# Cross-attention on 8 cores: where context products stand among the last steps, and where two engines branch

## The chip, the cores and the metric

One Trainium2 chip, 8 cores. Each core computes one of the 8 batch elements with the same program; nothing passes between cores. The metric is the device time in microseconds (us) of the slowest core, as a median of several runs; lower is better.

## The reference

```python
# per batch element: x and ctx are 512 x 256, 16 heads of 16 features
Q, K, V = x @ Wq.T + bq, ctx @ Wk.T + bk, ctx @ Wv.T + bv      # split into heads
attn = softmax(Q K^T / sqrt(16))                                # 512 x 512 per head
y = (attn V, heads joined) @ W_o.T + b_o + x
out = (y - mean(y)) / sqrt(var(y) + 1e-5) * gamma + beta        # over the 256 features
```

All in float32.

## The kernel before

Everything of one batch element stays on chip. The 16 heads are taken in 4 groups of 4 heads (a head has 32 partitions of its own, 16 of them used), and the 512 keys in 4 tiles of 128. A **step** n (0 to 15) is one group g = n // 4 with one key tile. For a step TensorE (PE) makes the transposed scores of four heads, ScalarE (ACT) takes their exponent into one of 12 buffers `probs`, and PE multiplies these with the values: `attend(n)`, the context product. The values have a column of ones beside them, so the same product gives the softmax's denominators. Step 0 is cut into two halves of the queries, so there are 17 units u of scores; `score(u)` for u = 10 to 16 stands for the last seven steps, n = 9 to 15.

The scores use three PSUM slots of two banks in turn. Each unit needs two slots and two exponents. `score(u)` (L275) waits until the first exponent of the unit before is done (L288). The last unit's exponents are cut by halves of the queries instead, and both wait for all of its scores (L457). `attend(n)` (L298) waits for its probs (L302), in group 1 for `bound_found` (L307), and at the first tile of groups 2 and 3 for the bank that it overwrites to have been read, `pv_copied` (L309). Group 3 (n = 12 to 15) is done in halves of the queries: half 0 goes to the bank of group 1, half 1 to that of group 2, so half 1 can't begin before VectorE (DVE) has read group 2.

DVE, per group (`normalize_group`): `turn` (transpose PSUM to SBUF, L599), `invert` (L605), `divide` (L610). Besides it splits x into a rounded high part and the rest (`split_x`, L576 and L582), sets the column of PSUM that carries epsilon (`begin_output`, L643, after the exponents that use those slots), turns the first two groups back (`turn_back`, L617), splits them (`split_context`), and does the two halves of group 3 (`normalize_last`).

PE's output stage: for each of four row tiles t `output_first` (seven matmuls, L332 and L335) and `output_last` (L340, after `turned_back`). Then ACT sums squares (L429), GpSimd (POOL) takes the power -1/2 (L761), DVE multiplies by gamma (`gain`, L671) and scales and adds beta (`scale`, L680), and SP and ACT store.

**The flag and the general path.** The kernel takes exponents without subtracting a row maximum. So it bounds the scores: `find_peaks` on DVE, two small matmuls on PE (`find_bound`, L322, after `attend(3)`), `compare_bound` on DVE (L561, L563), which writes `bounded`. Each engine waits for `bound_known`, reads the flag (`value_load`) and branches. With this input the bound holds and the short side is taken; the other one, a head by head softmax with row maxima, is some 2,000 PE instructions that are in the program and aren't executed. PE's flag is read at L390 and its branch is L391, behind the output stage. DVE's are L730 and L731, ahead of all of its divisions: both sides of the branch begin with `divide_groups()`. ACT's is behind its last exponent (L463, L464).

The queues are in order on each engine, and PE's order is written out by hand (L347 to L391):

```python
for n in range(7):
    score(10 + n)
    attend(n)
    if n == 3:
        find_bound()
for n in range(7, STEPS - T):
    attend(n)
for half in range(2):
    for n in range(STEPS - T, STEPS):
        attend(n, half)
```

Of the kernel before, what the change touches and what calls it, by code (L numbers as in the profile page):

```python
# [7 lines left out]
B, S, D, HEADS = 8, 512, 256, 16  # L8
# [3 lines left out]
T = S // P  # L12
HALF = S // 2
# [52 lines left out]
def cross_attention(nc, packed, vectors_in, out):  # L66
    with ExitStack() as stack:
# [161 lines left out]
        def _(pe):  # L229
# [138 lines left out]
            for t in range(T):  # L368
                score(6 + t)
                project_v(t)  # L370
            for n in range(7):
                score(10 + n)
                attend(n)
                if n == 3:
                    find_bound()
            for n in range(7, STEPS - T):
                attend(n)
            for half in range(2):
                for n in range(STEPS - T, STEPS):
                    attend(n, half)  # L380
            pe.wait_ge(x_split, 1)
            pe.wait_ge(centre_ready, 1)
            pe.wait_ge(context_low, 1)
            pe.wait_ge(o_w_split, 1)
            for t in range(T):
                output_first(0, t)
                output_last(0, t)

            pe.wait_ge(bound_known, 1)
            flag = pe.value_load(bounded[0:1, 0:1])  # L390
            with pe.If(flag == 0):  # L391
                i = 0
                for g in range(GROUPS):
                    for j in range(GROUP):
                        if i == 0:
                            pe.wait_ge(result_ready, T)
                        for t in range(T):
                            terms = head_terms(g, j)
                            for n, (keys, queries) in enumerate(terms):
                                last = nc.tensor.matmul(row_bank[t], queries[:, t * P:(t + 1) * P], keys,  # L400
                                                        start=n == 0, stop=n == len(terms) - 1)
                        last.then_inc(row_scores, 1)
                        pe.wait_ge(row_probs_ready, T * (i + 1))
                        for kt in range(T):
                            for t in range(T):
                                last = nc.tensor.transpose(row_bank[kt][:, t * P:(t + 1) * P],
                                                           row_probs[:, t, kt * P:(kt + 1) * P], ident)
                        last.then_inc(row_turned, 1)
                        pe.wait_ge(row_copied, i + 1)
                        if j == 0:  # L410
                            pe.wait_ge(pv_copied, DIVIDED + (g if g == GROUPS - 1 else max(g - 1, 0)))
                        for q0, q1 in ((0, HALF), (HALF, S)):
                            for kt in range(T):
                                last = nc.tensor.matmul(
                                    context_bank(g, q0, q1)[LANES * j:LANES * (j + 1)], v_ones[:, kt, GROUP * g + j, :],
                                    row_probsT[:, kt, q0:q1], start=kt == 0, stop=kt == T - 1)
                        last.then_inc(row_used, 1)
                        i += 1
                pe.wait_ge(context_low, 2)
                for t in range(T):  # L420
                    output_first(1, t)
                    output_last(1, t)

        @block.scalar
        def _(act):
# [6 lines left out]
            def store(run):  # L432
# [6 lines left out]
            nc.scalar.activation(spare[:], minus_half[:], ACT.Exp)  # L439

            act.wait_ge(qk_bias_loaded, 16)
            act.wait_ge(q_projected[Q0_FIRST], 1)
            nc.scalar.activation(q_rows[:, 0, 0:HALF], q0_banks[0], ACT.Identity,  # L443
                                 bias=qk_bias[:, Q0:Q0 + 1]).then_inc(q_biased[Q0_FIRST], 1)
            for u, (n, half) in enumerate(UNITS):
                if n >= PROBS:
                    act.wait_ge(probs_used, n - PROBS + 1)
                for part in range(2):
                    s = 2 * u + part
                    if n < STEPS - 1:  # L450
                        q0, q1 = (0, S) if half is None else (half * HALF, (half + 1) * HALF)
                        act.wait_ge(scores_ready, s + 1)
                        of = scores[:, (s + 1) % SLOTS, :, 0:q1 - q0]
                        to = probs[:, n % PROBS, 2 * part:2 * part + 2, q0:q1]
                    else:

                        act.wait_ge(scores_ready, 2 * len(UNITS))  # L457
                        of = scores[:, 0:2, :, part * HALF:(part + 1) * HALF]
                        to = probs[:, n % PROBS, :, part * HALF:(part + 1) * HALF].rearrange("p (a b) q -> p a b q", b=2)
                    nc.scalar.activation(to, of, ACT.Exp, scale=SCORE_SCALE).then_inc(probs_ready, 1)  # L460

            act.wait_ge(bound_known, 1)
            flag = act.value_load(bounded[0:1, 0:1])  # L463
            with act.If(flag == 0):  # L464
                mean_squares(0)
                store(0)
                for i in range(HEADS):
                    act.wait_ge(minus_max_ready, i + 1)
                    for t in range(T):
                        nc.scalar.activation(row_probs[:, t], row_bank[t], ACT.Exp, scale=SCORE_SCALE,  # L470
                                             bias=minus_max[:, t:t + 1]).then_inc(row_probs_ready, 1)
                mean_squares(1)
                store(1)
            with act.Else():
                mean_squares(0)
                store(0)

        @block.vector
        def _(dve):
            def add_bias(rows, bank, n):  # L480
                return nc.vector.tensor_scalar(rows, bank, qk_bias[:, n:n + 1], None, ALU.add)  # L481

            def first_block_keys(i):
# [1 line left out]
                    dve.wait_ge(qk_bias_loaded, 16)  # L485
                dve.wait_ge(k_projected[i], 1)
                add_bias(k_rows[:, 0, K0_SPANS[i]], k0_banks[i], K0).then_inc(k_biased[i], 1)

            def second_half_queries():
                dve.wait_ge(q_projected[Q0_SECOND], 1)  # L490
                add_bias(q_rows[:, 0, HALF:S], q0_banks[1], Q0).then_inc(q_biased[Q0_SECOND], 1)

            def second_block_queries():
                dve.wait_ge(q_projected[Q1_WHOLE], 1)
# [147 lines left out]
                for t in tiles:  # L642
                    nc.vector.memset(y_eps[t][:, D:D + 1], (LN_EPS * D) ** 0.5).then_inc(y_begun, 1)  # L643

            def finish(run):
                normalize_last(run, 0)
                normalize_last(run, 1)
                layer_norm(run)

            def centre_weights():  # L650
                dve.wait_ge(o_w_loaded, 16)
                for c in range(C):
# [27 lines left out]
                nc.vector.scalar_tensor_tensor(result[:, t], gained[:, t], rstd[:, t:t + 1], beta, ALU.mult,  # L680
                                               ALU.add).then_inc(result_ready, 1)

            def layer_norm(run):
                for t in range(T):
                    gain(run, t)
                    scale(run, t)

            def divide_groups():
                normalize_group(0, 0)
                split_x()  # L690
                begin_output(0, (0, 1))
                begin_output(0, (2, 3))
                normalize_group(0, 1)
                turn_back(0, 0)
                split_context(0)
                normalize_group(0, 2)
                finish(0)

            nc.vector.memset(warm[:], 0.0).then_inc(warm_ready, 1)  # L699
            first_block_keys(K0_FIRST)  # L700
            second_half_queries()
            first_block_keys(K0_SECOND)
            double_queries(1)
            first_block_keys(K0_REST)
            part_queries(1)
            spread_keys(1)
            second_block_queries()
# [17 lines left out]
            centre_matrix()  # L725
            compare_bound()


            dve.wait_ge(bound_known, 1)
            flag = dve.value_load(bounded[0:1, 0:1])  # L730
            with dve.If(flag == 0):  # L731
                divide_groups()
                i = 0
                for g in range(GROUPS):
                    for _ in range(GROUP):
                        dve.wait_ge(row_scores, i + 1)
                        nc.vector.reduce_max(row_max[:], row_banks, AX.X).then_inc(row_max_ready, 1)
                        dve.wait_ge(row_max_ready, i + 1)
                        nc.vector.tensor_scalar(minus_max[:], row_max[:], -SCORE_SCALE, None, ALU.mult).then_inc(
                            minus_max_ready, 1)  # L740
                        dve.wait_ge(row_turned, i + 1)
                        if i:
                            dve.wait_ge(row_used, i)
                        nc.vector.tensor_copy(row_probsT[:], row_banks).then_inc(row_copied, 1)
                        i += 1
                    if g < GROUPS - 1:
                        normalize_group(1, g)
                    if g == 1:
                        turn_back(1, 0)
                        split_context(1)  # L750
                begin_output(1, (0, 1, 2, 3))
                finish(1)
            with dve.Else():
                divide_groups()

        @block.gpsimd
        def _(pool):
# [75 lines left out]
```

## Time and profile before

| | |
|---|---|
| median of 3 runs | 65.83 us (65.81 to 66.03) |
| the profiled execution | 66.46 us; its slowest core's span is 64.8 us |
| spans of the cores | 63.1 to 64.8 us |
| busy in the span | PE 51.8 us, PE weight load 26.1, DVE 36.2, ACT 36.3, POOL 3.4 |
| instructions | 1252 |
| stores of the result | land 2.5 to 3.5 us after they are issued |
| first matmul of PE | 1.88 us |
| DVE's load of the flag | 0.54 us |

The span goes from the first to the last instruction of the slowest core, core 5; the 1.66 us between it and the execution's time lie outside. Times below count from the span's start. "q" behind an engine's name is its sequencer (PEldq is PE's), which hands instructions to the engine and can be ahead of it.

### The profile page before, as it was taken

To read this page: it belongs to the slowest core of one execution; us is meant where nothing else is said; L and a number is where in the kernel's file an instruction comes from. 1 tells how busy PE (TensorE), PEld (TensorE's weight loads), DVE (VectorE), ACT (ScalarE), POOL (GpSimd) and SP (SyncE) were. 2 spreads that over 40 slices of the span, in tenths; PEclk is the share of its full clock that TensorE was granted. 3 is DMA by queue.
4 is the path that set the end of the run, shared out by engine and by line. 5 is a ranking of instruction groups with operands and counts; after the bars stand their busy time and mean duration, and the time that the engine had idled before them with its cause. 6 is when DMAs were issued, how large, how long until landed. Compare 5 with 4: busy or idle time off the path is not lost.

```text
span 64.8 us, 1252 instructions; the slowest of 8 cores (63.1 to 64.8 us)
## 1 busy us (share of the span) xinstructions
PE 51.8 (80%) x404; PEld 26.1 (40%) x404; DVE 36.2 (56%) x90; ACT 36.3 (56%) x46; POOL 3.4 (5%) x10
## 2 busy tenths in 40 slices
PE   0899989998998889888898888989999399991000
PEld 0327635644445546545123332133333269980000
DVE  2000023679487289877899710069988878278400
ACT  2600205439779999999999999998000001942000
POOL 4200000000000000000000000000000000084000
PEclk9999999999999999999999999999999999999955
DMA  0699998940000000000000000000000000000720
GB/s 0 161 302 183 186 145 142 278 185 0 0 0 0 10 0 5 0 0 0 0 0 5 0 0 5 10 5 5 0 0 0 0 10 0 0 10 18 235 77 9
DMA packets 2011, 3.22 MB, mean 50 GB/s; under 512 B 208, under 2 KB 976, under 8 KB 2000
## 3 DMA queue, kind: packets, MB, share of 16 engines
q1 hardware_dynamic: 1856, 2.96, 19.0%
q10 hardware_dynamic: 144, 0.13, 0.6%
q8 instruction: 5, 0.08, 0.6%
q14 instruction: 6, 0.05, 0.3%
HBM read 2.56 MB, written 0.52 MB: 48 GB/s over the span
## 4 chain that ended last, share of the span: by engine, by line
PE 39%; ACT 20%; DVE 16%; issue 15%; DVEq 2%; POOL 1%; POOLq 0%; ACTq 0%
PE scores L293 19%; ACT probs L460 18%; PE pv L232 8%; PE pv L349 6%; PE pv L311 5%; DVE turned L599 3%; DVE gained L671 2%; ACT L429 2%; DVE x_low L582 2%; DVE x_high L576 2%; DVE context L610 1%; DVE contextT L617 1%; PE scores L332 1%; DVE result L680 1%; POOL rstd L761 1%
## 5 line engine op out<-in xcount | busy, mean ns | idle before, releaser
L460 ACT ACTIVATE probs<-scores 128x1024 f32<-128x1024 f32 (+1 forms) x34 | 31.3, 973 | 6.1 <-PE scores L293 5.4
L311 PE MATMUL pv<-probs,v_ones 128*32 128x512 f32 (+1 forms) x160 | 15.4, 512 | 1.3 <-DVE turned L599 1.3
L232 PE MATMUL pv<-inputs 128*128 128x256 f32 (+1 forms) x40 | 10.0, 380 | 0.0
L232 PEld LDWEIGHTS pv<-inputs 128*128 128x128 f32 x40 | 6.8, 203 | 4.7 <-issue 4.2
L293 PE MATMUL scores<-q_high,k_parts 32*128 32x512 f32 x48 | 6.1, 489 | 2.6 <-ACT probs L460 2.6
L311 PEld LDWEIGHTS pv<-probs,v_ones 128*32 128x32 f32 x160 | 4.6, 109 | 8.8 <-issue 7.9
L481 DVE TENSOR_SCALAR k_rows<-pv,inputs 128x128 f32<-128x128 f32 (+2 forms) x4 | 1.9, 484 | 9.0 <-PE pv L232 9.0
L429 ACT ACT_TABLE_LOAD x1 | 1.3, 1283 | 9.7 <-PE scores L340 9.7
L293 PEld LDWEIGHTS scores<-q_high,k_parts 32*128 32x128 f32 x48 | 2.6, 181 | 9.1 <-issue 9.1
L293 PE MATMUL scores<-q_rows,k_rows 16*128 16x512 f32 (+1 forms) x40 | 4.8, 551 | 0.9 <-ACT probs L460 0.4
L293 PE MATMUL scores<-q_low,k_parts 16*128 16x512 f32 x48 | 5.2, 393 | 0.0
L599 DVE STREAM_TRANSPOSE turned<-pv 128x512 f32<-128x512 f32 (+1 forms) x5 | 3.0, 599 | 3.8 <-PE pv L311 3.7
L349 PE MATMUL pv<-warm 128*128 128x512 bf16 x8 | 3.6, 628 | 1.9 <-DVE warm L699 1.9
L761 POOL TENSOR_TENSOR rstd<-var,minus_half 128x1 f32<-128x1 f32 x4 | 2.2, 548 | 55.6 <-ACT squares L429 55.6
L272 PE MATMUL pv<-inputs 128*128 128x256 f32 x16 | 4.5, 405 | 0.0
L272 PEld LDWEIGHTS pv<-inputs 128*128 128x128 f32 x16 | 2.7, 189 | 1.7 <-issue 1.5
L443 ACT ACTIVATE q_rows<-pv,inputs 128x256 f32<-128x256 f32 x1 | 0.5, 474 | 4.5 <-PE pv L232 4.5
L481 DVE TENSOR_SCALAR q_rows<-pv,inputs 128x256 f32<-128x256 f32 (+1 forms) x2 | 1.2, 616 | 3.0 <-PE pv L232 3.0
L332 PE MATMUL scores<-centre,x_high 128*128 128x256 f32 x8 | 2.7, 364 | 0.0
L293 PEld LDWEIGHTS scores<-q_rows,k_rows 16*128 16x128 f32 x40 | 1.7, 183 | 2.6 <-issue 2.6
L293 PEld LDWEIGHTS scores<-q_low,k_parts 16*128 16x128 f32 x48 | 2.7, 185 | 0.0
L349 PEld LDWEIGHTS pv<-warm 128*128 128x128 bf16 x8 | 1.0, 139 | 3.5 <-issue 3.5
(57 smaller groups left out, 53.4 us busy)
## 6 DMA issues: line engine op xcount, KB each, us to landing
inputs<-packed SPq DMA_DIRECT2D x5, 256.0 KB, 8.4
inputs<-packed SPq DMA_DIRECT2D x1, 388.0 KB, 3.8
inputs<-packed SPq DMA_DIRECT2D x1, 324.0 KB, 7.8
vectors<-vectors_in SPq DMA_DIRECT2D x1, 256.0 KB, 7.7
out<-result SPq DMA_DIRECT2D x1, 256.0 KB, 2.8
inputs<-packed SPq DMA_DIRECT2D x1, 128.0 KB, 7.9
vectors<-vectors_in SPq DMA_DIRECT2D x1, 128.0 KB, 8.7
out<-result ACTq DMA_DIRECT2D x1, 128.0 KB, 2.5
```

The source lines that it names most:

```text
L232: last = nc.tensor.matmul(bank, w[:, c], source[:, c], start=c == 0, stop=c == C - 1)
L272: last = nc.tensor.matmul(bank, key_tile(t)[:, c], v_w[:, c], start=c == 0, stop=c == C - 1)
L293: last = nc.tensor.matmul(score_bank(u, j)[:, 0:q1 - q0], keys[:, kt * P:(kt + 1) * P], queries[:, q0:q1], start=i == 0, stop=i == terms - 1)
L311: last = nc.tensor.matmul(context_bank(g, q0, q1)[LANES * j:LANES * (j + 1)], v_ones[:, kt, GROUP * g + j, :], probs[:, n % PROBS, j, q0:q ...
L332: nc.tensor.matmul(y_bank[t], part[:, t // 2, c, in_half], centre[:, c], start=c == 0 and part is x_high, stop=False)
L349: nc.tensor.matmul(pv[:, 0, :], warm[:, 0:P], warm[:], start=True, stop=True)
L429: nc.scalar.activation(squares[:, t], y_eps[t], ACT.Square, scale=D ** -0.5, accum_out=var[:, t:t + 1]).then_inc(var_ready, 1)
L460: nc.scalar.activation(to, of, ACT.Exp, scale=SCORE_SCALE).then_inc(probs_ready, 1)
L481: return nc.vector.tensor_scalar(rows, bank, qk_bias[:, n:n + 1], None, ALU.add)
L576: last = nc.vector.tensor_scalar(x_high[:, half, c], xT[half][:, c], qk_bias[:, O_BIAS + c:O_BIAS + c + 1], None, ALU.add)
L599: nc.vector.transpose(turned[:, b0:b1].rearrange("p n r -> p (n r)"), context_bank(g, b0 * LANES, b1 * LANES)).then_inc(pv_copied, 1)
L761: nc.gpsimd.tensor_tensor(rstd[:, t:t + 1], var[:, t:t + 1], minus_half[:], ALU.pow).then_inc(rstd_ready, 1)
```

## The change

Four parts.

- PE's order in the last seven steps. After each `score(u)`, u = 10 to 16, there now come 1, 2, 1, 2, 1, 2 and 3 context products, in place of one each and five more behind the last. `find_bound` still stands behind `attend(3)`.
- PE's wait for `bound_known`, its flag and its branch stand between half 0 and half 1 of group 3. Half 1 and the output stage (`last_products`) are written out on both sides of the branch.
- DVE does all of its divisions ahead of its branch. The flag is read between the two halves of group 3, and the branch stands behind the layer norm; its short side is empty. `normalize_group(0, 1)` moves ahead of the second `begin_output`. DVE's general side loses two operations for each head, which ACT takes.
- ACT takes two bias additions from DVE: the second half of block 0's queries (behind unit 0's exponents) and the last keys of block 0 (behind unit 1's). Behind its branch it does one `Square` of a single column, which loads that function's table there.

```diff
-            for n in range(7):
-                score(10 + n)
-                attend(n)
-                if n == 3:
-                    find_bound()
-            for n in range(7, STEPS - T):
-                attend(n)
-            for half in range(2):
+            score(10)
+            attend(0)
+            score(11)
+            attend(1)
+            attend(2)
+            score(12)
+            attend(3)
+            find_bound()
+            score(13)
+            attend(4)
+            attend(5)
+            score(14)
+            attend(6)
+            score(15)
+            attend(7)
+            attend(8)
+            score(16)
+            attend(9)
+            attend(10)
+            attend(11)
+            for n in range(STEPS - T, STEPS):
+                attend(n, 0)
+
+            def last_products():
                 for n in range(STEPS - T, STEPS):
-                    attend(n, half)
...
+                    attend(n, 1)
...
             pe.wait_ge(bound_known, 1)
             flag = pe.value_load(bounded[0:1, 0:1])
             with pe.If(flag == 0):
+                last_products()
                 i = 0
...
+            with pe.Else():
+                last_products()
...
+                if u == 0:
+                    act.wait_ge(q_projected[Q0_SECOND], 1)
+                    biased(q_rows[:, 0, HALF:S], q0_banks[1], Q0).then_inc(q_biased[Q0_SECOND], 1)
+                elif u == 1:
+                    act.wait_ge(k_projected[K0_REST], 1)
+                    biased(k_rows[:, 0, K0_SPANS[K0_REST]], k0_banks[K0_REST], K0).then_inc(k_biased[K0_REST], 1)
...
+            def bring_table():
+
+                nc.scalar.activation(spare[:], minus_half[:], ACT.Square)
...
             with act.Else():
-                mean_squares(0)
-                store(0)
+                bring_table()
+                finish(0)
...
             compare_bound()
-
+            normalize_group(0, 0)
+            split_x()
+            begin_output(0, (0, 1))
+            normalize_group(0, 1)
+            begin_output(0, (2, 3))
+            turn_back(0, 0)
+            split_context(0)
+            normalize_group(0, 2)
+            normalize_last(0, 0)
             dve.wait_ge(bound_known, 1)
             flag = dve.value_load(bounded[0:1, 0:1])
+            normalize_last(0, 1)
+            layer_norm()
             with dve.If(flag == 0):
-                divide_groups()
...
-            with dve.Else():
-                divide_groups()
```

## Rows read from the trace of the kernel before

**Rows 1.** Chain that ended last, core 5: start us, us, what.
```profile
34.18 0.14 issue
34.31 0.80 PE scores L293 x7
...
35.16 1.03 ACT probs L460
...
39.42 2.93 issue
...
50.51 0.72 DVE turned L599
...
51.37 1.93 PE pv L311 x32
```

**Rows 2.** Timeline of PE, core 5: start us, us, what, count, [idle before].
```profile
32.32 0.50 PE L293 MATMUL scores<-q_high,k_parts 32*128 32x512 f32 x4 [0.26 <-ACT probs L460]
...
32.99 1.07 PE L311 MATMUL pv<-probs,v_ones 128*32 128x512 f32 x8
...
37.89 0.25 PE L322 MATMUL pv<-inputs,peak_product 128*1 128x8 f32 x4
...
43.01 7.08 PE L311 MATMUL pv<-probs,v_ones 128*32 128x512 f32 x80
...
57.94 0.59 PE L340 MATMUL scores<-o_w_centred,contextT 128*128 128x256 f32 x2
```

**Rows 3.** Timelines of ACT, DVE and POOL, core 5.
```profile
19.15 26.00 ACT L460 ACTIVATE probs<-scores 128x1024 f32<-128x1024 f32 x26 [0.45 <-PE scores L293]
54.83 1.28 ACT L429 ACT_TABLE_LOAD   x1 [9.68 <-PE scores L340]
...
42.43 0.72 DVE L599 STREAM_TRANSPOSE turned<-pv 128x512 f32<-128x512 f32 x1 [3.74 <-PE pv L311]
...
43.95 1.14 DVE L576 TENSOR_SCALAR x_high<-inputs 128x256 fp32r<-128x256 f32 x4
...
48.56 0.71 DVE L617 STREAM_TRANSPOSE contextT<-context 128x512 f32<-128x512 f32 x1
...
60.46 0.48 DVE L680 SCALAR_TENSOR_TENSOR result<-gained,rstd,vectors 128x256 f32<-128x256 f32 x1 [0.17 <-DVE gained L671]
...
59.25 0.55 POOL L761 TENSOR_TENSOR rstd<-var,minus_half 128x1 f32<-128x1 f32 x1 [0.71 <-ACT squares L429]
```

**Rows 4.** Groups by line and form, core 5: busy us, mean ns | idle before.
```profile
L481 DVE TENSOR_SCALAR q_rows<-pv,inputs 128x256 f32<-128x256 f32 x1 | 0.5, 483 | 2.1 <-PE pv L232 2.1
...
L443 ACT ACTIVATE q_rows<-pv,inputs 128x256 f32<-128x256 f32 x1 | 0.5, 474 | 4.5 <-PE pv L232 4.5
```

**Rows 5.** PE's weight loads and sequencer; core 5, the last line core 4.
```profile
44.75 0.13 PEld L311 LDWEIGHTS pv<-probs,v_ones 128*32 128x32 f32 x4 [0.30 <-issue]
...
L302 PEldq EVENT_SEMAPHORE  x1: 51/51/51, 44.8 to 44.8; - x1
...
L390 PEldq TENSOR_LOAD <-bounded x1: 489/489/489, 56.0 to 56.0; - x1
...
L391 PEldq COMPARE_BRANCH  x1: 3742/3742/3742, 56.5 to 56.5; - x1
...
L391 PEldq COMPARE_BRANCH  x1: 3302/3302/3302, 56.6 to 56.6; - x1
```

**Rows 6.** Windows of cores 5, 1, 3 (PEclk third from last); timelines of cores 5, 1.
```profile
61.50:62.00 0.50, 0.00 (x0) 0.00 (x0) 0.00 (x0) 0.00 (x0) 0.00 (x0) 0.76 0.22 72
...
59.50:60.00 0.50, 0.00 (x0) 0.00 (x0) 0.21 (x1) 0.00 (x0) 0.00 (x0) 0.59 0.79 246
...
62.50:63.00 0.50, 0.00 (x0) 0.00 (x0) 0.00 (x0) 0.00 (x0) 0.00 (x0) 0.90 0.06 14
...
5.25 1.91 PE L232 MATMUL pv<-inputs 128*128 128x256 f32 x4
...
5.12 1.03 PE L232 MATMUL pv<-inputs 128*128 128x256 f32 x4
```

More of the change, by code:

```diff
@@ L370, in _ @@
                 project_v(t)
-            for n in range(7):
-                score(10 + n)
-                attend(n)
-                if n == 3:
-                    find_bound()
-            for n in range(7, STEPS - T):
-                attend(n)
-            for half in range(2):
-                for n in range(STEPS - T, STEPS):
-                    attend(n, half)
[L381 to L387, printed above, removed]
+            score(10)
[21 more added lines that the diff above has]
+            def last_products():
+                for n in range(STEPS - T, STEPS):
+                    attend(n, 1)
+                pe.wait_ge(x_split, 1)
+                pe.wait_ge(centre_ready, 1)
+                pe.wait_ge(context_low, 1)
+                pe.wait_ge(o_w_split, 1)
+                for t in range(T):
+                    output_first(0, t)
+                    output_last(0, t)
             pe.wait_ge(bound_known, 1)
@@ L441, in _, with biased @@
             act.wait_ge(qk_bias_loaded, 16)
+            def biased(rows, bank, n):
+                return nc.scalar.activation(rows, bank, ACT.Identity, bias=qk_bias[:, n:n + 1])
             act.wait_ge(q_projected[Q0_FIRST], 1)
-            nc.scalar.activation(q_rows[:, 0, 0:HALF], q0_banks[0], ACT.Identity,
-                                 bias=qk_bias[:, Q0:Q0 + 1]).then_inc(q_biased[Q0_FIRST], 1)
+            biased(q_rows[:, 0, 0:HALF], q0_banks[0], Q0).then_inc(q_biased[Q0_FIRST], 1)
             for u, (n, half) in enumerate(UNITS):
@@ L460, in _, with finish @@
                     nc.scalar.activation(to, of, ACT.Exp, scale=SCORE_SCALE).then_inc(probs_ready, 1)
+                if u == 0:
[4 more added lines that the diff above has]
+                    biased(k_rows[:, 0, K0_SPANS[K0_REST]], k0_banks[K0_REST], K0).then_inc(k_biased[K0_REST], 1)
+            def finish(run):
+                mean_squares(run)
+                store(run)
+            def bring_table():
+                nc.scalar.activation(spare[:], minus_half[:], ACT.Square)
             act.wait_ge(bound_known, 1)
@@ L464, in _ @@
             with act.If(flag == 0):
-                mean_squares(0)
-                store(0)
+                bring_table()
+                finish(0)
                 for i in range(HEADS):
+                    act.wait_ge(row_max_ready, i + 1)
+                    nc.scalar.activation(minus_max[:], row_max[:], ACT.Identity, scale=-SCORE_SCALE).then_inc(minus_max_ready, 1)
                     act.wait_ge(minus_max_ready, i + 1)
@@ L471, in _ @@
                                              bias=minus_max[:, t:t + 1]).then_inc(row_probs_ready, 1)
-                mean_squares(1)
-                store(1)
+                    act.wait_ge(row_turned, i + 1)
+                    if i:
+                        act.wait_ge(row_used, i)
+                    nc.scalar.activation(row_probsT[:], row_banks, ACT.Identity).then_inc(row_copied, 1)
+                finish(1)
             with act.Else():
-                mean_squares(0)
-                store(0)
+                bring_table()
+                finish(0)
         @block.vector
@@ L487, in first_block_keys @@
                 add_bias(k_rows[:, 0, K0_SPANS[i]], k0_banks[i], K0).then_inc(k_biased[i], 1)
-            def second_half_queries():
-                dve.wait_ge(q_projected[Q0_SECOND], 1)
-                add_bias(q_rows[:, 0, HALF:S], q0_banks[1], Q0).then_inc(q_biased[Q0_SECOND], 1)
             def second_block_queries():
@@ L643, in begin_output @@
                     nc.vector.memset(y_eps[t][:, D:D + 1], (LN_EPS * D) ** 0.5).then_inc(y_begun, 1)
[L645 to L648, printed above, removed]
             def centre_weights():
@@ L681, in scale, with layer_norm, layer_norm_again @@
                                                ALU.add).then_inc(result_ready, 1)
-            def layer_norm(run):
+            def layer_norm():
                 for t in range(T):
[L685 to L697, printed above, removed]
+                    gain(0, t)
+                    scale(0, t)
+            def layer_norm_again():
+                dve.wait_ge(var_ready, 2 * T)
+                for t in range(T):
+                    nc.vector.tensor_tensor(gained[:, t], y_bank[t], gamma, ALU.mult).then_inc(gained_ready, 1)
+                dve.wait_ge(gained_ready, 2 * T)
+                dve.wait_ge(rstd_ready, 2 * T)
+                dve.wait_ge(stored, 16 * len(STORES))
+                for t in range(T):
+                    nc.vector.scalar_tensor_tensor(result[:, t], gained[:, t], rstd[:, t:t + 1], beta, ALU.mult,
+                                                   ALU.add).then_inc(result_ready, 1)
             nc.vector.memset(warm[:], 0.0).then_inc(warm_ready, 1)
             first_block_keys(K0_FIRST)
-            second_half_queries()
             first_block_keys(K0_SECOND)
             double_queries(1)
-            first_block_keys(K0_REST)
             part_queries(1)
@@ L737, in _ @@
                         nc.vector.reduce_max(row_max[:], row_banks, AX.X).then_inc(row_max_ready, 1)
[L738 to L744, printed above, removed]
                         i += 1
@@ L751, in _ @@
                 begin_output(1, (0, 1, 2, 3))
-                finish(1)
-            with dve.Else():
-                divide_groups()
+                normalize_last(1, 0)
+                normalize_last(1, 1)
+                layer_norm_again()
         @block.gpsimd
```

## The prediction

> **What bounds the kernel now.** I read the chain of waits first. From 20 us on it alternates between an exponent of ACT and the scores that wait for it: 1.03 us of exponent, 0.14 to the score's start, 0.80 until its first half is out [rows 1]. ACT runs 26 exponents in 26.00 us without a gap, to 45.15 [rows 3]. So ACT and the loop through PE are both full, at 2.00 us a unit, and PE idles 0.26 us a unit [rows 2]. Then the chain leaves ACT for DVE: behind its flag 2.93 us pass in which DVE does nothing [rows 1], although group 0's products are long there, so the first `turn` starts at 42.43 [rows 3]. From there DVE is full and late. PE ends half 0 of group 3 at 50.09 (43.01 + 7.08 [rows 2]) and waits for DVE's `turn` of group 2 (50.51 to 51.23) to start half 1 at 51.37 [rows 1]. From that start to the last output matmul's end (57.94 + 0.59 = 58.53 [rows 2]) lie 7.16 us with no wait. Behind it come 2.41 us of layer norm to 60.94 [rows 3] and the store. The number to predict is therefore the start of half 1, H (51.37), then what lies behind it.
>
> **PE's new order.** A score takes PE 0.67 us (32.32 to 32.99 [rows 2]), a context product x: 80 records in 7.08 us are six whole ones and four halves, x = 0.86 a whole one and 0.45 a half (7.08 = 6 x 0.86 + 4 x 0.45 + the last one's tail of 0.12). A unit with one product needs 1.53 of its 2.00 us; with two 0.67 + 1.72 = 2.39, so the next score comes 0.39 to 0.40 late, and nothing gives that back since ACT has no gap. Score by score from 30.31, with a score free 1.17 us after its predecessor's first exponent began, and that exponent 0.83 after its score began:
> - score 11 at 32.32; two products end 34.71, so score 12 at 34.71 (34.31 before), its exponent at 35.54;
> - score 13 at 36.71 (one product and the bound's 0.25 us [rows 2] fit in). `attend(4)` waits for `compare_bound`'s first half, 0.1 us: two products end 39.22;
> - score 14 at 39.22, score 15 at 41.22, two products end 43.62, score 16 at 43.62 (42.33 before).
> ACT's last exponents then end at 46.5, 1.35 later than now. But PE's products are further: three behind score 16 end 44.29 + 2.58 = 46.87, half 0 at 46.87 + 1.80 + 0.12 = 48.8, against 50.09. PE gains 1.3 us.
>
> **DVE without its branch.** The bound is known at about 37.6 (0.9 before today's, as `find_bound` is a step ahead). Group 0's division (42.43 to 43.95 [rows 3], with the overlap 1.5) runs 37.6 to 39.1, `split_x` to 42.0, then the first `begin_output` waits for unit 15's exponents, 44.15. Group 1 follows to 45.8; the second `begin_output` waits for ACT's end, 46.6. From `turn_back` to the `turn` of group 2 pass 1.95 us (48.56 to 50.51 [rows 1, 3]), so that `turn` runs 48.6 to 49.3, and DVE would let half 1 begin at 49.5: 1.9 us ahead of today's 51.37. What DVE's branch cost is thus hidden or gone, and ACT's later end eats a part.
>
> **PE's branch, the new wait.** Today PE's branch lies at the end and is covered by layer norm and store. Now half 1 is behind it. What does it cost? PE's sequencer is ahead of PE by two products: the wait of `attend(10)` is passed at 44.8, when `attend(8)` starts (44.75) [rows 5]. That is 32 instructions (16 weight loads, 16 matmuls). So at the branch too: the flag was read at 56.0 with some 33 instructions of the last two output tiles still to run. In the new order two half products are behind when the sequencer comes to the flag, which is the start of `attend(14, 0)`, 46.87 + 0.90 = 47.8. The load takes 0.49 (plus 0.05 for the wait), and the branch 3.30 to 3.74 us before anything behind it is issued [rows 5]; DVE's took 3.0 (0.07 + 2.93 [rows 1]). The flag is thus in hand at 48.35, and half 1 starts at 48.35 + 3.5 + 0.1 = 51.95, between 51.45 (3.0) and 52.2 (3.74). I take 3.5, the middle of PE's own two, since it is the same engine that jumps over the same code. This is 0.6 later than before and 2.4 behind what DVE would allow. Nothing hides it: PE has 1.0 us of work queued under a stall of 4.
>
> The sequencer's depth is where the Trainium skill and the trace differ. "TensorE: Matmul & The Clock Gate", section on the array and queue depths, gives TensorE's queue 64 entries. By that the flag would be read at the start of half 0, 46.9, and half 1 would start at 51.05, 0.3 ahead of today. The row's 32 decides.
>
> **The gap and the clock.** PE idles from 48.8 to 51.95, 3.15 us; now it is 1.28 us in this place, and the granted clock stays 1.00 (2.4 GHz). How long PE may idle before it falls shows at the end: the clock falls to half (1.2 GHz) inside the window 61.5 to 62 on core 5 (mean 0.76, so at 61.76), 3.2 us behind the last matmul at 58.53; on core 1 at 59.59 (0.59), 2.3 behind; on core 3 at 62.9 (0.90), 4.9 behind [rows 6]. A gap of 3.15 us reaches into that spread, and the time is the slowest core's. At the kernel's start the cores that get the full clock late are the slow ones: the first four projection matmuls take 1.91 us on core 5 and 1.03 on core 1 [rows 6], and core 5 ends 1.7 us later. I expect the fall to hit the slow cores. Its price: PE worked at the low level for 3.2 us (core 1, from 1.88 to 5.1) and 3.4 to 5.3 us (core 5) at the start. In such a stretch half of the time is lost: 1.6 to 2.6 us out of half 1 and the first output tiles. I take 1.6, the least, because the fall comes at the gap's very end. The other end is nothing.
>
> **ACT's table.** `bring_table` runs after ACT's branch, in idle time (ACT now idles 9.68 us [rows 3]; still over 5). It removes 1.28 us [rows 3] ahead of the first squares. But the end is set by the last tile: today its `gain` waits behind DVE's backlog. Without it, POOL's root ends 59.25 + 0.55 = 59.80 [rows 3], DVE's `scale` follows 0.09 later and takes 0.48: 60.37 instead of 60.94. Worth 0.57. If output tiles are spaced wider (1.26 us now, DVE needs 1.07 a tile), this stays.
>
> **The rest.** The two bias additions cost the same on ACT as on DVE (474 and 483 ns [rows 4]); ACT is idle then, waiting for scores. Only the start may slip: 0.05, counted in H's 0.1. If ACT were late there, one addition, 0.5 us, is the bound. DVE's flag load, 0.54 us, falls beside `turn_back` with DVE early. DVE's branch at the end, 3 us from about 60.6, is covered by the store, which lands 3.5 us behind the last result; were it longer than that, it would add at most some 0.3. The general side, shorter or not, isn't executed.
>
> **The sum.** H +0.6, clock +1.6, table -0.57, start 0: +1.6 us on the profiled 66.46, 68.1. The median of runs is 0.63 below the profiled execution: 65.83 + 1.6 = 67.4 us.
>
> **The rivals.**
> - *The clock holds.* All as above without the fall: +0.6 - 0.57, so 65.5 to 66.3, near 65.9. For it: on core 3 the clock held 4.9 us. Against: 2.3 and 3.2 on the others, and all eight cores would have to hold.
> - *PE's branch is cheap there* (the other side). Fetching is what I take the 3.5 us to be, and the new target lies elsewhere in the code; if it is issued in under 1 us, half 1 starts at 49.5 by DVE, 1.87 earlier, the gap is 0.7 and the clock holds: 65.83 - 1.87 - 0.35 (DVE's four tiles at 1.07 then bind a little) = 63.6. It decides faster from slower at a branch of about 2.7 us, if the clock holds there; between, at 2 us, H is 50.5 and the time 64.4. For it: nothing in rows but that both branches seen jump far too. "Advanced Engine Details and Errata", section "Control Flow Timing", gives a compare-and-branch about 108 ns; by that alone this rival would hold. The trace has 3.0 to 3.7 us for a taken far one.
> - *Two stalls.* The short side is some 150 instructions; if it runs out of what the jump fetched, a second stall of up to 2 us comes in half 1 or the output stage: 68 to 70.
>
> **How the numbers follow.** My forecast (branch 3.0 to 3.74 us, clock falls) 0.58, range of its own 66.7 to 68.3. Clock holds 0.14. Cheap branch, or one partly hidden, 0.20. Two stalls 0.08. Measurement tells 0.5%, 0.33 us, from no change. Faster: 0.20 and a quarter of "clock holds", 0.24. Same: the middle of "clock holds", 0.10. Slower 0.66. Likeliest 67.4. The range, with a part of the cheap case in: 64.3 to 68.6.
>
> **What would show it.** Right: COMPARE_BRANCH of PE at about 48.4 for over 3 us; half 1 at 51.5 to 52.2 with "issue" ahead of it, not DVE's `turn`; `turned` of group 2 done by 49.5; granted clock 0.5 somewhere from 51 to 55 and half products twice as long; exponents with three gaps of 0.4 and an end near 46.5; a table load before 50. Wrong: half 1 that starts right behind `turned`, or clock 1.00 throughout, or an exponent end above 47.

## The result and the profile after: 67.75 us, slower by 2.7%

Median 67.75 us (67.47 to 68.14, 4 runs) against 65.93 us (65.81 to 66.22, 4 runs) for the kernel before: ratio 1.0275, 95% interval 1.0198 to 1.0352. The prediction had 67.4 us, range 64.3 to 68.6, and 0.66 for slower. Some executions are longer, with a lower granted clock on one die; the ratios and intervals leave these out.

The profiled execution took 67.47 us, its slowest core (core 2) a span of 65.9. The page's head and its clock slices come first; a digit of PEclk is the granted clock in tenths.

```profile
span 65.9 us, 1253 instructions; the slowest of 8 cores (62.9 to 65.9 us)
...
PE   0899988998899889888899999899990399999000
...
PEclk9999999999999999999999999999999756999999
```

PE has one hole, at 49.4 to 52.1 us, and the clock is low right behind it. The chain of waits (start us, us, what) names what stands around the hole. The lines answer to [rows 1].

```profile
32.56 0.74 PE scores L293 x7
33.30 1.85 PE pv L311 x16
35.16 0.67 PE scores L293 x7
...
49.14 0.72 DVE turned L636
...
51.30 0.81 issue
52.11 3.56 PE pv L311 x32
```

DVE's `turn` of group 2 ends at 49.86, 1.4 us earlier than before. Half 1 doesn't follow it at 50.0, it follows at 52.11, where the chain has nothing but "issue". It then takes 3.56 us in place of 1.93 [rows 1]. PE's sequencer shows what "issue" is; these are the flag's load and the branch on core 2, then the branch on core 7, the longest (they answer to [rows 5]):

```profile
L407 PEldq TENSOR_LOAD <-bounded x1: 488/488/488, 48.0 to 48.0; - x1
L408 PEldq COMPARE_BRANCH  x1: 3318/3318/3318, 48.5 to 48.5; - x1
...
L408 PEldq COMPARE_BRANCH  x1: 3890/3890/3890, 48.6 to 48.6; - x1
```

The branch is passed at 51.83, then half 1 is issued. PE's timeline of core 2, and half 1 on core 0 (the answer to [rows 2]):

```profile
33.23 1.92 PE L311 MATMUL pv<-probs,v_ones 128*32 128x512 f32 x16
35.09 0.50 PE L293 MATMUL scores<-q_high,k_parts 32*128 32x512 f32 x4
...
44.81 4.51 PE L311 MATMUL pv<-probs,v_ones 128*32 128x512 f32 x56
52.11 3.56 PE L311 MATMUL pv<-probs,v_ones 128*32 128x256 f32 x32 [2.79 <-DVE turned L636]
...
60.30 0.59 PE L340 MATMUL scores<-o_w_centred,contextT 128*128 128x256 f32 x2
...
51.30 1.93 PE L311 MATMUL pv<-probs,v_ones 128*32 128x256 f32 x32 [2.95 <-DVE turned L636]
```

The bracket puts the 2.79 us down to DVE's `turn`, the last semaphore that half 1 waits for; it had been set for 2.2 us, and the branch is what was missing. The clock adds to the hole. Here is how the same 32 matmuls differ: windows of core 2, then of core 0 (the third number from the end is the granted clock).

```profile
51.50:52.00 0.50, 0.00 (x0) 0.00 (x0) 0.39 (x2) 0.00 (x0) 0.00 (x0) 1.00 0.00 0
52.00:52.50 0.50, 0.39 (x4) 0.23 (x8) 0.40 (x1) 0.00 (x0) 0.00 (x0) 0.54 0.12 33
52.50:55.00 2.50, 2.50 (x28) 1.35 (x24) 0.04 (x1) 0.00 (x0) 0.00 (x0) 0.50 0.00 0
55.00:55.50 0.50, 0.50 (x8) 0.00 (x0) 0.00 (x0) 0.00 (x0) 0.00 (x0) 0.55 0.00 0
...
51.30:53.20 1.90, 1.90 (x33) 1.13 (x33) 0.27 (x1) 0.00 (x0) 0.00 (x0) 1.00 0.03 9
```

On core 2 the clock fell to half (1.2 GHz) at 52.04, 2.7 us behind the last matmul, and was back at 55.45. Five of eight cores fell, 2.1 to 2.7 us behind their last matmul; cores 0, 4 and 5 idled 2.95 to 3.20 us and held 1.00. The spans split the same way: 62.9, 63.8 and 64.0 for these three, 64.5 to 65.9 for the others, about 1 us of which, at most, is a later start (`score(10)` begins at 29.55 to 29.88 on the three, at 29.98 to 30.59 on the others).

ACT, POOL and DVE at the end of core 2 (the answer to [rows 3]):

```profile
35.91 3.94 ACT L482 ACTIVATE probs<-scores 128x1024 f32<-128x1024 f32 x4 [0.58 <-PE scores L293]
...
45.02 1.94 ACT L482 ACTIVATE probs<-scores 128x1024 f32<-128x1024 f32 x2 [0.63 <-PE scores L293]
46.97 1.28 ACT L496 ACT_TABLE_LOAD   x1
...
44.52 0.09 DVE L680 MEMSET scores<- 128x1 f32 x2 [2.42 <-ACT probs L482]
...
47.10 0.09 DVE L680 MEMSET scores<- 128x1 f32 x2 [0.81 <-ACT probs L482]
...
62.26 0.49 DVE L712 SCALAR_TENSOR_TENSOR result<-gained,rstd,vectors 128x256 f32<-128x256 f32 x1 [0.27 <-POOL rstd L793]
```

The exponents have three gaps of 0.58 to 0.63 us, and DVE waits 2.42 and 0.81 us for them at `begin_output`. The table load is out of the way. The last result is done at 62.75, 1.86 us behind the last output matmul (60.89); before it was 2.41.

### The profile page after: what moved, and what is told of

Its sections match the earlier page's. It is cut to its first block, busy times and chain, and to the rows that moved or that the text cites. A ratio compares the mean times of both kernels' runs of the same rounds, so it can differ in the third digit from the quotient of the medians.

```text
span 65.9 us, 1253 instructions; the slowest of 8 cores (62.9 to 65.9 us)
## 1 busy us (share of the span) xinstructions
PE 53.4 (81%) x404; PEld 26.7 (40%) x404; DVE 35.8 (54%) x88; ACT 37.5 (57%) x49; POOL 3.4 (5%) x10
## 4 chain that ended last, share of the span: by engine, by line
PE 56%; ACT 20%; issue 9%; DVE 7%; POOLq 1%; ACTq 1%; DVEq 0%
PE scores L293 21%; ACT probs L482 18%; PE pv L311 15%; PE pv L349 5%; PE pv L232 5%; PE scores L332 3%; PE scores L340 3%; PE scores L335 2%; DVE turned L636 2%; PE scores L345 1%; DVE contextT L654 1%; POOLq L67 1%; DVE warm L731 1%; DVE result L712 1%; ACT squares L449 1%
## 5 line engine op out<-in xcount | busy, mean ns | idle before, releaser
L311 PE MATMUL pv<-probs,v_ones 128*32 128x512 f32 (+1 forms) x160 | 17.0, 560 | 2.8 <-DVE turned L636 2.8
L449 ACT ACTIVATE squares<-scores 128x257 f32<-128x257 f32 x4 | 1.5, 386 | 11.1 <-PE scores L340 11.1
L522 DVE TENSOR_SCALAR k_rows<-pv,inputs 128x128 f32<-128x128 f32 (+1 forms) x3 | 1.5, 484 | 10.7 <-PE pv L232 10.7
L712 DVE SCALAR_TENSOR_TENSOR result<-gained,rstd,vectors 128x256 f32<-128x256 f32 x4 | 1.9, 485 | 1.1 <-POOL rstd L793 1.1
```

Source lines behind the costliest of these rows:

```text
L311: last = nc.tensor.matmul(context_bank(g, q0, q1)[LANES * j:LANES * (j + 1)], v_ones[:, kt, GROUP * g + j, :], probs[:, n % PROBS, j, q0:q ...
L449: nc.scalar.activation(squares[:, t], y_eps[t], ACT.Square, scale=D ** -0.5, accum_out=var[:, t:t + 1]).then_inc(var_ready, 1)
```

## The experiments

Each ratio is to runs of the kernel before beside it on the same chip, with its 95% interval; two chips were used, so kernels are compared by their ratios and traces. "H" is the start of half 1.

**1. PE's branch back at the end.** The changed kernel otherwise.

```diff
+            last_products()
             pe.wait_ge(bound_known, 1)
             flag = pe.value_load(bounded[0:1, 0:1])
             with pe.If(flag == 0):
-                last_products()
...
-            with pe.Else():
-                last_products()
```

> The changed kernel with one thing undone: PE's flag and branch stand behind the output stage again. Theory (PE's branch stalls PE between the halves, and the idle stretch lets the clock fall): half 1 starts right behind DVE's turn of group 2, at about 50.0, with about 1 us of idle time and a granted clock of 1.00 on all cores; against the changed kernel 2.1 us for the stall and 1.75 for the clock, less 0.3 because DVE's four tiles at 1.07 us then bind: 67.75 - 3.55 = 64.2 us. Rival (the new order of the products costs, since ACT's exponents end 1.3 us later): it keeps that loss and stays at 66 us or above.

Measured: 64.43 us, ratio 0.974 (0.970 to 0.979); the kernel before took 66.1 beside it. PE's timeline, core 5:

```profile
44.84 4.51 PE L311 MATMUL pv<-probs,v_ones 128*32 128x512 f32 x56
50.03 1.93 PE L311 MATMUL pv<-probs,v_ones 128*32 128x256 f32 x32 [0.68 <-DVE turned L634]
```

H is 50.03, straight behind DVE, and the clock is 1.00 from there to the last matmul on all eight cores. The place of PE's branch alone turns a gain of 2.6% into a loss of 2.7%. The order of the products is the same in both kernels, so the rival, that the order costs, falls.

**2. PE's branch between the halves, in the kernel before.** Nothing else of the change.

```diff
-            for half in range(2):
-                for n in range(STEPS - T, STEPS):
-                    attend(n, half)
...
+            for n in range(STEPS - T, STEPS):
+                attend(n, 0)
+
+            def last_products():
...
             with pe.If(flag == 0):
+                last_products()
...
+            with pe.Else():
+                last_products()
```

> The kernel before with one thing done: PE's flag and branch between half 0 and half 1, half 1 and the output stage on both sides. Theory: the flag is read when attend(14, 0) starts, 49.1, the branch is over 4.0 us later, half 1 starts at 53.1 to 53.3 in place of 51.4 (+1.8), PE idles 3 us and the clock falls on some cores (+1.7): 69.4 us; if the clock held on all cores, 67.7. Rival (the branch is hidden behind DVE's late turn): 65.9.

Measured: 67.52 us, ratio 1.019 (1.014 to 1.024). Slower, as the theory has it, but the 69.4 us missed. H came as forecast on the cores that began late: 53.11 on core 3 (forecast 53.1 to 53.3). But cores 0, 2 and 3, all with H at 52.9 to 53.1, held the clock; the five that fell had H at 51.7 to 52.8. The two losses didn't meet on one core. Core 7's windows, then its half 1:

```profile
52.00:52.50 0.50, 0.00 (x0) 0.00 (x0) 0.40 (x2) 0.00 (x0) 0.00 (x0) 0.96 0.00 0
52.50:53.00 0.50, 0.23 (x4) 0.23 (x8) 0.40 (x2) 0.00 (x0) 0.00 (x0) 0.50 0.00 0
```

```profile
52.77 3.44 PE L311 MATMUL pv<-probs,v_ones 128*32 128x256 f32 x32 [3.26 <-DVE turned L605]
```

On cores 1, 4, 5 and 6 it fell when half 1 had already run for 0.56 to 0.85 us, so work that has begun again doesn't at once protect it. The second part of the miss is behind the last result: on core 7 that is done 2.9 us later than on the slowest core of the kernel before (63.85 against 60.94), but the span ends only 1.2 later. The last store is quicker. Below are the packets of code during that store (count, MB, share of the DMA engines' time) and its time from issue to landing (the last number), first in the kernel before (core 5, 60.7 us to the end):

```profile
q8 instruction: 1, 0.02, 3.2%
out<-result SPq DMA_DIRECT2D x1, 128.0 KB, 3.5
```

In the changed kernel (core 2, 62.8 to 65.7 us):

```profile
q14 instruction: 1, 0.01, 3.3%
out<-result SPq DMA_DIRECT2D x1, 128.0 KB, 2.8
```

In this kernel (core 7, 63.9 to 65.8 us) the instruction queues are empty, and these are all the queues:

```profile
q1 hardware_dynamic: 144, 0.13, 20.1%
q10 hardware_dynamic: 122, 0.11, 16.6%
out<-result SPq DMA_DIRECT2D x1, 128.0 KB, 1.7
```

In the kernel before, PE's branch at 56.5 is followed by two 16 KB packets of code, at 57.5 and 61.0, and the second runs beside the last store, which is issued at 61.03. Here the branch is at 48.7 and the packets are at 49.8 and 53.3, long before the store. In the changed kernel it is an 8 KB packet at 63.46, behind DVE's branch at 62.28. The pairing has no exception: on the eight cores of this experiment no packet of code runs beside the last store, and it lands in 1.72 to 1.81 us; on all 96 cores of the other traces one or two do, and it takes 2.12 to 4.13. So the code that a late branch brings in goes with a store that is at least 0.3 us longer. That the one holds up the other is the reading; no run varied the packets alone.

**3. Eight filler matmuls ahead of PE's flag, in the changed kernel.**

```diff
+            pe.wait_ge(probs_ready, 2 * len(UNITS))
+            for _ in range(8):
+                nc.tensor.matmul(scores[:, 1, 0, :], warm[:, 0:P], warm[:], start=True, stop=True)
             pe.wait_ge(bound_known, 1)
```

> The changed kernel with eight filler matmuls (128x512, bf16, into a free bank, result unused) between half 0 and the flag. They keep PE at work for 1.7 us of the stall, and put the flag some 0.45 us later, since PE's sequencer is 32 instructions ahead and these are 16 of them. Theory: idle stretch 1.9 in place of 3.1 us, granted clock 1.00 on all cores, half 1 0.45 later: 67.75 + 0.45 - 1.75 = 66.45 us. Rival (the clock isn't what costs, only the stall): 68.2. If the clock falls all the same with 1.9 us of idle time, 68.2 too, and the windows show it.

Measured: 66.1 us (10 runs), the same as the kernel before beside it, ratio 1.001 (0.996 to 1.005). Core 7, the last line a window (the granted clock third from the end):

```profile
49.42 1.90 PE L408 MATMUL scores<-warm 128*128 128x512 bf16 x8
52.76 1.93 PE L311 MATMUL pv<-probs,v_ones 128*32 128x256 f32 x32 [1.44 <-issue]
...
52.70:54.70 2.00, 1.94 (x33) 1.20 (x33) 0.02 (x1) 0.00 (x0) 0.00 (x0) 1.00 0.04 8
```

H is no earlier than in the changed kernel (51.6 to 52.8 against 51.3 to 52.7, 0.3 later in the mean of the cores). PE idles 1.4 to 1.9 us, and the granted clock is 1.00 on all eight cores from there to the last matmul. Work that computes nothing made the kernel faster by 1.65 us by the medians, or 2.7% by the two ratios. That is the clock's share, at the least, since the fillers also put H a little later; the rival, the stall alone, had 68.2.

**4. The new order of scores and products, in the kernel before.** The edit is the first part of the diff above, up to `attend(11)`.

> The kernel before with only the new order of scores and context products in the last seven steps. Theory: three gaps of 0.4 to 0.6 us between exponents, ACT's end 1.35 us later and PE's half 0 done 1.3 us earlier, but DVE's turn of group 2 sets half 1 either way: 65.9 us, within 0.3. Rival (ACT's later end costs): 67.2.

Measured: 66.5 us against 66.1, ratio 1.005 (1.001 to 1.010). The order costs 0.3 us there: the second `begin_output` now waits 1.26 us for ACT's later end (core 4), and group 1's `turn` stands behind it. The traces bear out the small difference: counted from the start of `score(10)`, H comes after 21.21 to 21.26 us, against 20.88 to 21.20 before. The rival's 67.2 is out.

**5. The table load alone, in the kernel before.**

```diff
             with act.Else():
+                nc.scalar.activation(spare[:], minus_half[:], ACT.Square)
                 mean_squares(0)
```

> The kernel before with one thing done: one Square of a single column behind ACT's branch, which loads the table in ACT's idle time. Theory: 1.28 us fewer ahead of the first squares, of which the last tile keeps 0.57 (its root and scale then follow the output stage in place of DVE's backlog): 65.5 us against 66.1 for the kernel before, ratio 0.991. Rival (all of the 1.28 us comes through): 64.8, ratio 0.981. Rival (nothing does): 66.1.

Measured: 66.12 against 66.51 us (12 and 17 runs), ratio 0.993 (0.988 to 0.997); 0.991 was expected. In its trace the last result ends 60.10, 1.87 us behind the last output matmul at 58.23, where it was 2.41 before. By medians and ratio the 1.28 us load was worth 0.4 to 0.5; both rivals are outside the interval.

**6. Experiment 1 with the old order of PE.** This is the changed kernel with PE's whole program in the order of the kernel before.

> The kernel with PE's branch back at the end, and the order of scores and products of the kernel before (one product to each unit, five behind). Theory: PE then ends half 0 at 50.1 to 50.3 and goes into half 1 without a wait, where the new order ends half 0 at 49.3 and waits 0.7 us for DVE; half 1 starts 0.1 to 0.3 later: 64.6 us. The order is thus worth next to nothing as DVE stands. Rival (the new order carries the gain of that kernel): 65.7.

Measured: 64.61 us, ratio 0.977 (0.969 to 0.985). So the gain of experiment 1 is that of DVE and ACT; PE's new order adds nothing that could be measured (0.974 against 0.977; counted from `score(10)`, H comes 0.13 us later here). PE runs half 0 into half 1 without a wait:

```profile
42.90 8.81 PE L311 MATMUL pv<-probs,v_ones 128*32 128x512 f32 x112
```

**7. Experiment 1, with DVE's group 1 ahead of both `begin_output`.**

```diff
             split_x()
-            begin_output(0, (0, 1))
             normalize_group(0, 1)
-            begin_output(0, (2, 3))
             turn_back(0, 0)
             split_context(0)
+            begin_output(0, (0, 1))
+            begin_output(0, (2, 3))
             normalize_group(0, 2)
```

> The kernel with PE's branch at the end, and DVE's group 1, turn_back and split_context ahead of both begin_output, so that DVE waits for ACT's exponents only behind them (2.4 and 0.8 us of waits there now). Theory: the turn of group 2 ends 0.7 to 1.3 earlier, PE has no idle time between the halves (0.68 now), and everything behind is 0.68 earlier: 63.75 us. Rival (the end is set by DVE's tiles or the stores): 64.4.

Measured: 63.72 us, ratio 0.962 (0.954 to 0.970), and once more:

> The kernel with PE's branch at the end and DVE's group 1 ahead of both begin_output, once more beside the next one: 63.7 us.

63.61 us, ratio 0.955 (0.950 to 0.960). PE has no hole left from the last score on, which the timeline of core 1 shows as one piece for 88 records:

```profile
44.98 6.24 PE L311 MATMUL pv<-probs,v_ones 128*32 128x512 f32 x88
```

**8. The same with products 1, 2, 1, 2, 2, 2, 2.**

```diff
             attend(6)
+            attend(7)
             score(15)
-            attend(7)
             attend(8)
+            attend(9)
             score(16)
-            attend(9)
             attend(10)
             attend(11)
```

> As the last one, and the products behind scores 10 to 16 are 1, 2, 1, 2, 2, 2, 2 in place of 1, 2, 1, 2, 1, 2, 3. PE has 0.46 us less idle time, ACT's exponents end 0.4 later. Theory: half 0 ends 0.45 earlier, and as DVE is ahead, so does all behind it: 63.3 us. Rival (ACT's later end, or DVE's turn of group 2, takes it back): 63.75.

Measured: 63.44 us, ratio 0.955 (0.944 to 0.966), and again beside the last one:

> The same with products 1, 2, 1, 2, 2, 2, 2 behind the last seven scores, once more: if the 0.46 us of PE's idle time comes through, 63.25 and the ratio to the kernel before 0.7% lower than the last one's. Rival (the intervals can't tell them apart): both 63.5 to 63.7.

63.74 us, ratio 0.964 (0.957 to 0.970), against 0.955 for the one it was to beat. Not faster by the medians. The traces show 0.33 us: counted from `score(10)`, H comes after 18.24 to 18.28 us on the 16 cores of the two traces, against 18.57 to 18.62 for the last kernel, where 0.45 was forecast, and from there to the last output matmul both take 7.14 us. This is smaller than the spread of the last store, which takes 3.0 to 4.0 us here and 2.2 to 4.1 in the last kernel. Whether it reaches the time can't be told from these runs.

**9. PE's branch between the halves, with PE's part of the general path left out.** The side that isn't taken is then half 1 and the output stage alone; the output for this input is the whole one.

```diff
             with pe.If(flag == 0):
                 last_products()
-                i = 0
-                for g in range(GROUPS):
...
             with pe.Else():
                 last_products()
```

> The changed kernel with PE's part of the general path left out (its side that isn't taken is half 1 and the output stage alone, some 150 instructions in place of 2,000), so the taken branch jumps a short way. Theory (the 3.3 to 3.9 us are the fetch of far code): a second side that is near is partly or wholly in hand: the branch takes under 1.5 us, half 1 starts by DVE's turn at 50.0 and the clock stays at 1.00: 64.4 us. Rival (a taken branch of PE costs its 3.4 us wherever it goes, or waits for PE): 67.75.

Measured: 64.86 us, ratio 0.977 (0.968 to 0.986). The branch and half 1 on core 7:

```profile
L408 PEldq COMPARE_BRANCH  x1: 361/361/361, 48.6 to 48.6; - x1
...
50.13 1.50 PE L311 MATMUL pv<-probs,v_ones 128*32 128x256 f32 x24 [0.68 <-DVE turned L605]
52.24 0.64 PE L311 MATMUL pv<-probs,v_ones 128*32 128x256 f32 x8 [0.60 <-issue]
```

361 ns on every core in place of 3.3 to 3.9 us: what costs is how much code the branch jumps over. PE isn't waited for, and a taken branch as such is cheap. Half 1 has a second hole of 0.60 us for which PE waits on no engine. From H to the last output matmul it makes 7.98 us in place of 7.16 (0.55 to 1.10 more on the eight cores), enough to account for what this kernel is slower than experiment 1. A packet of the instruction queue starts at 49.8, so I take the hole for code that wasn't in hand, which is the rival of two stalls in small; this isn't shown. "Runtime: NRT & Kernel Launch" of the Trainium skill, section "Instruction fetch mechanics", says that a taken branch whose target is outside the two pages held has to wait for a fetch; the two durations agree with it.

## Why the prediction was right, and which steps were off

- **What bounds the kernel before: right.** DVE's empty time behind its flag set H. With it gone (experiment 6) the kernel gains 2.3%, of which the table is 0.7% (experiment 5).
- **PE's branch becomes the wait: right.** Forecast H 51.95, measured 52.11 on core 2. Two terms were off and nearly cancel. A pair of products takes 1.86 us from its first start to the next score's (33.23 to 35.09), not 1.72: a product followed by a score costs 0.14 more than one followed by a product. That put half 0's end at 49.32 where 48.8 was forecast; 0.24 of this is core 2's later start (its score 11 begins at 32.56, not 32.32), 0.28 the pairs. The other term: the sequencer was further ahead than the 32 instructions from [rows 5]: the flag was read at 48.0, 0.3 before `attend(14, 0)` starts at 48.28, some 40 instructions ahead. The 64 entries of "TensorE: Matmul & The Clock Gate" in the Trainium skill would have put it at 47.4; the trace stands between, nearer to the row.
- **The branch's price: range too narrow.** 3.31 to 3.89 us were measured, 3.30 to 3.74 given. Core 7 with 3.89 has the latest H, 52.73. On core 2 it was 3.32, not 3.5, and half 1 followed 0.28 behind it, not 0.1.
- **The clock: right in kind and in price.** Half 1 and the output stage took 8.78 us on core 2 (52.11 to 60.89) in place of 7.16: 1.62 us, 1.6 forecast; 1.28 to 1.62 on the five cores. Experiment 3 gives 1.65 us for it. The text said that it would hit the cores that are late already. In this profile it did: the five that fell began `score(10)` at 29.98 to 30.59, the three that held at 29.55 to 29.88. Experiment 2 shows the reverse, 29.16 to 29.75 for the five that fell and 30.39 to 30.48 for the three that held, so it is no rule, and here it was luck.
- **ACT's exponents: mis-sized.** Three gaps of 0.58 to 0.63, forecast 0.4 to 0.5, from the same 0.14; ACT's end 46.96, forecast 46.5. DVE's `turn` of group 2 ended 49.86, not 49.3, for that reason and the later start. It was of no account here, and the sign "done by 49.5" missed, but it is what bounds experiment 1.
- **The table: right.** 0.55 us less behind the last matmul, 0.57 forecast; by itself (experiment 5) 0.4 to 0.5 of it reached the time.
- **Missing from the sum: the stores.** The prediction left the time behind the last result as it was. From last result to the span's end core 2 takes 3.2 us against 3.9 before, where the code of PE's branch no longer comes in beside the last store (experiment 2). It also called DVE's branch at the end covered by the store; the store takes 2.2 to 2.8 us here, where it takes 1.7 to 1.8 without a branch near the end, so it may well have a price of its own.
- **The sum: partly luck.** On the profiled execution 68.1 was forecast, and 67.47 came. The terms measured on core 2 (H 0.74, clock 1.62, table -0.55) make +1.8, but with the stores at -0.7 the spans differ by 1.1 only. The median was reached from there by -0.63, the distance of the kernel before; here the profiled execution is 0.28 below the median. The two misses work against each other, and so 67.4 stands 0.35 from 67.75.
- **The cheap-branch rival** gave 63.6. The kernel with a cheap branch in that place (experiment 9) takes 64.9, the one with no branch there (experiment 1) 64.4. The rival had DVE let half 1 begin at 49.5, where DVE's later end of group 2 holds it to 50.0. Its border between faster and slower, a branch of 2.7 us, doesn't follow from its own terms: with the clock held, 2.7 us gives H 51.15 and 65.0 us, and the time of the kernel before is reached at 3.5.

## What to carry to other kernels

A branch costs by what is queued behind it and by how much code it jumps over, 3 to 4 us here over a long side that isn't taken and 0.4 over a short one: put it where the engine's work is over, or keep the rare side out of the common one's way. The end isn't quite free either: with packets of code beside it the last store took 2.1 to 4.1 us in place of 1.7 to 1.8. A hole in TensorE's work can be paid twice, as time and as clock, and work that computes nothing can buy the second part back (2.7% here). Before products are packed more tightly, see which engine they wait for: the new order was worth nothing while DVE set the start of half 1.

## What the runs showed that I had not expected

- The clock's fall is only loosely tied to the length of the idle stretch. On the changed kernel and experiment 2, 10 of 16 cores fell with 2.8 to 3.4 us of it; cores with 3.1 and 3.2 us held; none of the 24 cores fell with 1.1 to 1.9 us (experiments 3 and 4, the kernel before). Once down on core 2 it stayed for 3.4 us, and a fall can come when the matmuls are running again.
- ACT's flag and branch cost nothing in the changed kernel: its sequencer took them while the last exponents ran, and the table load begins at 46.97, at once behind them.
- The last store landed 1.7 to 4.1 us after its issue, fastest where no packet of code ran beside it.
